# Criss-cross attention on one core: values projected before attention instead of x attended and then projected

**Profile.** One profiled execution on the slowest core, in us unless ns is written; L12 is line 12 of the kernel. 1 busy time (PEld: TensorE's weight loads), 2 busy tenths in 40 slices (PEclk: granted clock), 3 DMA queues, 4 the chain that ended last, 5 costly groups with the idle time before them and its releaser, 6 DMA issues.

```text
span 4907.0 us, 100698 instructions
## 1 busy us (share of the span) xinstructions
PE 4720.6 (96%) x31520; PEld 4034.3 (82%) x31520; DVE 2191.7 (45%) x3506; ACT 2066.1 (42%) x3687; POOL 1105.7 (23%) x548
## 2 busy tenths in 40 slices
PE   9999999999977999999999999999999999999999
PEld 6887787787774799599689869968986995997799
DVE  2666766666665432433333243343334334333432
ACT  3435445444443443444334344443434444343443
POOL 0313313322322132022112202301220230221123
PEclk9779779778868999999999999999999999999999
DMA  9559559559636676767767767776776767677676
GB/s 337 188 186 343 205 191 349 205 191 335 222 118 177 174 207 202 189 190 206 199 175 205 204 173 206 208 200 181 204 206 172 209 199 206 181 205 204 173 211 185
DMA packets 635731, 1021.02 MB, mean 208 GB/s; under 512 B 34496, under 2 KB 444736, under 8 KB 635712
## 3 DMA queue, kind: packets, MB, share of 16 engines
q1 hardware_dynamic: 635712, 1020.80, 68.9%
HBM read 662.06 MB, written 358.61 MB: 208 GB/s over the span
## 4 chain that ended last, share of the span: by engine, by line
PE 66%; DMA 1%; ACT 0%; POOL 0%; issue 0%; DVE 0%; SPq 0%; POOLq 0%; ACTq 0%; DVEq 0%
PE ps_b L914 34%; PE ps_b L898 15%; PE ps_b L875 13%; PE ps_b L888 5%; DMA probs<-col_probs 1%; POOL y L1089 0%; ACT y L990 0%; DMA gamma<-gamma_dram 0%; ACT y L970 0%; DVE y L1048 0%; ACT x_res L964 0%; DVE y L1038 0%; SPq L788 0%; SPq L806 0%; DVE w_lo L1020 0%
## 5 line engine op out<-in xcount | busy, mean ns | idle before, releaser
L914 PE MATMUL ps_b<-parts,w_hi 128*128 128x288 f32 x8192 | 1675.3, 299 | 6.1 <-ACT y L990 6.1
L914 PEld LDWEIGHTS ps_b<-parts,w_hi 128*128 128x128 f32 x8192 | 1318.9, 189 | 8.0 <-ACT y L990 8.0
L1089 POOL TENSOR_TENSOR y<-y,x_res 128x1152 f32 x256 | 679.0, 2652 | 2711.5 <-ACT y L990 2596.0
L914 PE MATMUL ps_b<-parts,w_lo 128*128 128x288 f32 x4096 | 1210.4, 296 | 0.0
L1048 DVE TENSOR_TENSOR y<-ps_b,y 128x576 f32 x512 | 387.9, 758 | 1488.2 <-PE ps_b L898 1488.2
L990 ACT ACTIVATE y<-ps_b,gamma_bv,gamma 128x288 f32 (+1 forms) x1024 | 606.1, 592 | 824.8 <-PE ps_b L914 798.3
L914 PEld LDWEIGHTS ps_b<-parts,w_lo 128*128 128x128 f32 x4096 | 775.5, 189 | 0.0
L898 PE MATMUL ps_b<-probs,xt_in 96*128 96x96 f32 x6144 | 750.7, 281 | 17.6 <-DVE y L1038 9.9
L898 PEld LDWEIGHTS ps_b<-probs,xt_in 96*128 96x128 f32 x6144 | 738.6, 198 | 20.8 <-issue 11.1
L980 ACT ACTIVATE parts<-y 128x576 fp32r (+1 forms) x512 | 351.6, 687 | 608.6 <-DVE y L1048 608.6
L251 PE MATMUL ps_a<-x_in,wkq 128*128 128x384 f32 x1536 | 574.6, 498 | 0.0
(11 more groups left out here) (52 smaller groups left out, 4109.1 us busy)
## 6 DMA issues: line engine op xcount, KB each, us to landing
xt_in<-x_t SPq DMA_DIRECT2D x384, 576.0 KB, 6.2
x_in<-x_dram SPq DMA_DIRECT2D x192, 768.0 KB, 7.8
x_t<-xt_out SPq DMA_DIRECT2D x192, 768.0 KB, 8.8
x_res<-x_dram SPq DMA_DIRECT2D x256, 576.0 KB, 5.5
out_dram<-y SPq DMA_DIRECT2D x256, 576.0 KB, 3.4
parts<-x_t SPq DMA_DIRECT2D x128, 576.0 KB, 4.3
row_probs<-p_row_out SPq DMA_DIRECT2D x96, 288.0 KB, 9.1
col_probs<-p_col_out SPq DMA_DIRECT2D x96, 288.0 KB, 9.2
```

The lines of the kernel that those rows point to most:

```text
L914: mm = nc.tensor.matmul(ps[:, CT + m, 0:UP], w[:, t, cols], v[p][:, t, :], start=(n == 0), stop=(n == 3 * CT - 1))
L1089: nc.gpsimd.tensor_tensor(part, part, x_res[p][:, :, :], ALU.add).then_inc(final_done, 1)
```

**Old kernel.**

| | before |
|---|---|
| time, median of 3 runs | 4899.39 us |
| span of the profiled execution | 4907.0 us |
| TensorE (PE) busy | 4720.6 us, 96% |
| VectorE (DVE) busy | 2191.7 us, 45% |
| ScalarE (ACT) busy | 2066.1 us, 42% |
| GpSimd (POOL) busy | 1105.7 us, 23% |
| DMA queue, bytes and share of 16 engines | 1020.80 MB, 68.9% |
| second stage starts | about 1,540 us into the span |

**Reference program.**

```python
q = einsum('oc,bchw->bohw', Wq, x) + bq
k = einsum('oc,bchw->bohw', Wk, x) + bk
v = einsum('oc,bchw->bohw', Wv, x) + bv
e_h = einsum('bchw,bcgw->bhwg', q, k)          # the diagonal is masked
e_w = einsum('bchw,bchv->bhwv', q, k)
attn = softmax(concatenate([e_h, e_w], -1), -1)
out_h = einsum('bcgw,bhwg->bchw', v, attn[..., :96])
out_w = einsum('bchv,bhwv->bchw', v, attn[..., 96:])
return gamma[0] * (out_h + out_w) + x
```

**Modification.** The first stage no longer transposes or stores x; its x blocks only project q and k. The second stage has for each image a values phase and an attention phase. In the values phase, x is loaded straight into the resident `y` in blocks of 4 image rows, split into high and low, and each tile of 128 pixels is the stationary operand against 512 moving columns of the split, gamma-scaled Wv, in the same three products; the result has pixels in partitions and goes, with the bias added, to `v_t` in DRAM. In the attention phase, 24 row units and 24 column units of 4 lines load `v_t` and probabilities through 3 slots, and each runs 16 products of 128 channels (stationary) by 96 pixels (moving) into one half of PSUM; VectorE adds them onto `y`, which already holds x. Three row units come first, then the columns, then the other rows. Most output blocks are stored during the next image's values phase. The transposes of attended columns, the copies around them, the affine step on ScalarE, the add on GpSimd and the second load of x are gone.

```diff
-    attention_weights(nc, x, wkq_t, bias_kq, ident, diag, x_t, row_probs, col_probs)
-    attend_and_project(nc, x, wv_t, bv, gamma, ident, x_t, row_probs, col_probs, out)
+    attention_weights(nc, x, wkq_t, bias_kq, ident, diag, row_probs, col_probs)
+    project_and_attend(nc, x, wv_t, bv, gamma, ident, v_t, row_probs, col_probs, out)
...
-                for g in range(G - 1):
-                    turn(g)
-
                 pe.wait_ge(kq_kept[bank], FROM + used)
...
-                turn(G - 1)
...
-    R = 3
+    R = 4
     UP = R * W
...
+    NS = 3
+    EARLY = NS
+    NU = 2 * NB
...
+            def values(b, i2, p):
+                pe.wait_ge(lo_done[p], BASE + b * (NB // 2) + i2 + 1)
+                for j in range(G):
+                    bank = bank_of(p, j)
+
+                    pe.wait_ge(v_kept, BASE + b * TILES + i2 * ROT + bank - ROT + 1)
+                    pe.wait_ge(att_kept, BASE + b * NU * 2 - (2 if bank < CT else 0))
+                    n = 0
                     for t in range(CT):
...
+                        for xs, w in ((x_hi, w_hi), (x_hi, w_lo), (x_lo, w_hi)):
+                            mm = nc.tensor.matmul(ps[:, bank, 0:C], xs[p][:, t, j * P:(j + 1) * P], w[:, t, :],
+                                                  start=(n == 0), stop=(n == 3 * CT - 1))
+                            n += 1
+                    mm.then_inc(v_mm, 1)
+
+            def unit(b, s, k, hf, used):
+                pe.wait_ge(unit_in[k], BASE + (b * (NU // NS) + used + 1) * 32)
                 for t in range(CT):
+                    if t % 2 == 0:
+
+                        pe.wait_ge(att_kept, BASE + (b * NU + s - 2) * 2 + t // 2 + 1)
                     for r in range(R):
...
+                        mm = nc.tensor.matmul(ps[:, hf * CT + t, r * W:(r + 1) * W],
+                                              vt_in[k][:, r, t * P:(t + 1) * P], probs[k][:, r, :],
                                               start=True, stop=True)
...
+            def slot_free(b, s):
+
+                sp.wait_ge(att_mm, BASE + (b * NU + s - NS + 1) * 2)
...
+            def low(b, i2, p):
+                dve.wait_ge(hi_done[p], BASE + b * (NB // 2) + i2 + 1)
+                nc.vector.tensor_tensor(x_lo[p], pixels(0, CT, i2 * 2 + p), x_hi[p].bitcast(F32),
+                                        ALU.subtract).then_inc(lo_done[p], 1)
+
+            def keep(b, i2, p):
+                dve.wait_ge(v_stored[p], BASE + (b * (NB // 2) + i2) * 16)
+                for j in range(G):
+                    bank = bank_of(p, j)
+                    dve.wait_ge(v_mm, BASE + b * TILES + i2 * ROT + bank + 1)
+                    nc.vector.tensor_tensor(vt_out[p][:, j, :], ps[:, bank, 0:C], bias[:, :],
+                                            ALU.add).then_inc(v_kept, 1)
+
+            def add(b, s, hf, place, u, flat):
+                for t in range(0, CT, 2):
+                    dve.wait_ge(att_mm, BASE + (b * NU + s) * 2 + t // 2 + 1)
+                    part = place(t, t + 2, u)
+                    got = ps[:, hf * CT + t:hf * CT + t + 2, 0:UP]
+                    if not flat:
+                        got = got.rearrange("p t (w h) -> p t h w", w=R)
+                    nc.vector.tensor_tensor(part, got, part, ALU.add).then_inc(att_kept, 1)
```

More of the change, by code:

```diff
@@ L56, in attention_weights @@
     PER = CH // R
[L57 removed]
+    assert H == W and CH * NCH == H and HALF * 2 == BODIES
     with ExitStack() as ctx:
@@ L373, in x_block @@
                 bank = k % 2
[L375 to L383, removed]
+                if softmax:
+                    softmax()
                 act.wait_ge(kq_done[k], FROM + b * BODIES + i + 1)
@@ L597, in exp_body @@
                     for k in range(SLOTS):
-                        x_block(b, i, k, lambda j: sums(c, i * SLOTS + k, j))
+                        for j in range(2):
+                            sums(c, i * SLOTS + k, j)
                 loop(dve, HALF, exp_body)
@@ L673, in _, with project_and_attend @@
             loop(pool, B, image)
-def attend_and_project(nc, x, wv_t, bv_d, gamma_d, ident_d, x_t, row_probs, col_probs, out):
+def project_and_attend(nc, x, wv_t, bv_d, gamma_d, ident_d, v_t, row_probs, col_probs, out):
     B, C, H, W = x.shape
     CT = C // P
-    R = 3
+    R = 4
     UP = R * W
[L681 to L685, removed]
+    NB = H // R
+    G = UP // P
+    TILES = NB * G
+    ROT = 2 * G
+    NS = 3
+    EARLY = NS
+    NU = 2 * NB
+    SIX = 6
+    OS = 8
+    LAG = 6
+    assert H == W and UP == G * P and NB % OS == 0 and NB % SIX == 0 and NU % SIX == 0
+    assert NB - EARLY == LAG // 2 * SIX + NS and NS * R * C <= 4 * CT * UP and B > 1
     with ExitStack() as ctx:
@@ L698, in attend_and_project @@
         y = sb("y", [P, CT, H * W])
-        probs = [sb(f"probs{p}", [H, R, W]) for p in range(SLOTS)]
-        x_res = [sb(f"x_res{p}", [P, CT, UP]) for p in range(2)]
+        probs = [sb(f"probs{k}", [H, R, W]) for k in range(NS)]
+        vt_out = [sb(f"vt_out{p}", [P, G, C]) for p in range(2)]
+        w_hi = sb("w_hi", [P, CT, C], F32R)
+        w_lo = sb("w_lo", [P, CT, C], F32R)
+        bias = sb("bias", [P, C])
         parts = sb("parts", [P, 4 * CT * UP], F32R)
@@ L705, in part @@
             return parts[:, j * CT * UP:(j + 1) * CT * UP].rearrange("p (t n) -> p t n", t=CT)
[L706 to L720, removed]
+        x_hi, x_lo = [part(0), part(2)], [part(1), part(3)]
+        vt_in = [parts[0:H, k * R * C:(k + 1) * R * C].bitcast(F32).rearrange("s (r c) -> s r c", r=R)
+                 for k in range(NS)]
+        w_raw = y[:, CT - 1, H * W - CT * C:H * W].rearrange("p (t o) -> p t o", t=CT)
+        scratch = y[:, CT - 2, H * W - 2 * BANK:H * W]
+        bv_cols = scratch[:, 0:C].rearrange("p (t m) -> p t m", t=CT)
+        ident = scratch[:, C:C + P]
+        bv = scratch[:, C + P:C + P + CT]
+        gamma = scratch[:, C + P + CT:C + P + CT + 1]
         ps = ctx.enter_context(nc.psum_tensor("ps_b", [P, 8, BANK], F32))
@@ L725, in attend_and_project @@
         params_in = ctx.enter_context(nc.semaphore("params_in"))
-        ident_in = ctx.enter_context(nc.semaphore("ident_in"))
+        w_scaled = ctx.enter_context(nc.semaphore("w_scaled"))
         w_split = ctx.enter_context(nc.semaphore("w_split"))
[L728 to L738, removed]
+        bv_spread = ctx.enter_context(nc.semaphore("bv_spread"))
+        bias_mm = ctx.enter_context(nc.semaphore("bias_mm"))
+        bias_done = ctx.enter_context(nc.semaphore("bias_done"))
+        x_loaded = [sem(f"x_loaded{p}") for p in range(2)]
         hi_done = [sem(f"hi_done{p}") for p in range(2)]
         lo_done = [sem(f"lo_done{p}") for p in range(2)]
[L741 to L746, removed]
+        v_mm = sem("v_mm")
+        v_kept = sem("v_kept")
+        v_stored = [sem(f"v_stored{p}") for p in range(2)]
+        unit_in = [sem(f"unit_in{k}") for k in range(NS)]
+        att_mm = sem("att_mm")
+        att_kept = sem("att_kept")
+        out_stored = [sem(f"out_stored{k}") for k in range(OS)]
+        BASE = 8
         def apart(eng):
@@ L754, in loop, with pixels, columns, bank_of @@
                 body(i)
[L756 to L779, removed]
+        def pixels(t0, t1, i):
+            return y[:, t0:t1, bass.ds(i * UP, UP)]
+        def columns(t0, t1, u):
+            return y[:, t0:t1, :].rearrange("p t (h w) -> p t h w", h=H)[:, :, :, bass.ds(u * R, R)]
+        def bank_of(p, j):
+            return p * G + j
+        def slot(j):
+            return j % NS
+        def half(j):
+            return (EARLY + j) % 2
         block = ctx.enter_context(nc.Block())
@@ L854, in _ @@
-            load_cols(0, 0, 0, 0)
-            sp.dma_start(ident[:, :], ident_d[0:H, 0:H]).then_inc(ident_in, 16)
-            sp.dma_start(w_raw, wv_t.rearrange("(t p) o -> p t o", p=P)).then_inc(params_in, 16)
-            sp.dma_start(bv[:, :], bv_d).then_inc(params_in, 16)
-            sp.dma_start(gamma[:, :], gamma_d).then_inc(params_in, 16)
-            for k in range(1, SLOTS):
-                load_cols(0, k, 0, k)
-            if B > 1:
-                loop(sp, B - 1, lambda b: image(b, True))
@@ new lines, in step @@
+            def step(b, o, j, after, stores, loads):
+                i = o * OS + j
+                if loads:
+                    if after:
+                        out_left(b - 1, o + (j + 2) // OS, (j + 2) % OS)
+                    sp.wait_ge(hi_done[j % 2], BASE + b * (NB // 2) + o * (OS // 2) + j // 2 + 1)
+                    apart(sp)
+                    load_x(b, i + 2, j % 2)
+                if after and stores:
+                    store_out(b - 1, i + LAG, (j + LAG) % OS, i + LAG + NB + 1)
+                store_v(b, i, o * (OS // 2) + j // 2, j % 2)
@@ new lines, in attend @@
+            def attend(b, more):
+                for k in range(NS):
+                    sp.wait_ge(v_stored[k % 2], BASE + (b * (NB // 2) + k // 2 + 1) * 16)
+                    apart(sp)
```

(117 more changed lines are left out.)

288 lines of the change are left out of this document (55 added, 233 removed).

**Effect.** Run time went up by 15.0%.

The kernel after takes 5636.56 us (median of 4 runs, 5632.99 to 5638.41) against 4899.7 us for the kernel before: a ratio of 1.150, 95% interval 1.148 to 1.151. It is slower by 737 us, where 320 us less were forecast. Medians and ranges in this document are of all runs of a kernel; the ratios leave out runs that lie more than 1.5% above the fastest of the same kernel.

The account below looks back on a forecast made before the run. DMA was taken to bound the first stage's x phases, TensorE the second stage, with attention close to its transfers. 4,899 less 150 (first stage) and 165 net (130 projection, 145 attention, 110 given back): about 4,580 us, range 4,400 to 4,740.

Parts of the forecast that it names:

- The first stage: x phases: without the 151 MB store of transposed x, image 0 loses about 50 us, later ones 10 to 30; 150 taken.
- the better of the two cases: Seven later x phases: TensorE does not fall to half clock and become the limit, so each loses 30 us, not 10.
- The projection: Second stage: same columns in 6,912 matmuls of 512, 222 ns each instead of 12,288 at 136 ns; 130 us less.
- The attention: Second stage: column attention, about 885 us, becomes a second row attention at 120 ns an instruction, 740 us; 145 us less.
- The transfers: Attention phase: with three slots it runs close to its transfers, 270 GB/s needed against 255 to 290 at most.
- The 110 us that I had given back: Second stage: 14 us an image lost to near-limit transfers and to refilling at an image's two phase borders.
- The adds: VectorE in the attention: adds, 758 ns for 576 elements in the kernel before, stay below TensorE.
- The way to the other side that I named: Attention bound by transfers and latency under 220 GB/s, 45 us an image more; first stage gains 60; 4,930 us; slower 0.05.

Follow-up runs that it names:

- a bridge of nothing else: Kernel after, plus 46 unused fp32 products of the attention's narrow form (96 rows, 96 columns) an image between values and attention; 4902.14 us, one run.

**Why the prediction was wrong.**

The kernel was 737 us slower because its attention matmuls, 12,288 instructions, ran at the half TensorE clock (granted clock 0.50): 213 ns each instead of the 120 ns that I had counted, 1,143 us in all. The forecast was 4,580 us, the measured time 5,637 us; the rest of the sum was near the mark or on the good side.

- **The first stage, forecast 150 us less, gave 221 us.** It no longer transposes and stores x, and the second stage started at 1306 us instead of 1527 us. I had counted 50 us for the first image, and 10 to 30 for each later one, by whether TensorE keeps the full clock while x passes through. The energies of the first image start 36 us earlier (73.1 us instead of 109.6), and each later image gives about 27 us more; the clock in those phases was mostly full (1.00 and 0.85 in two windows). So the better of the two cases nearly came true. Sign and mechanism were right, the size too small.
- **The projection, forecast 222 ns for a matmul of 512 columns, took 226 ns** at clock 1.00. The price was right, though not by its working: 16 ns over the columns' share of the old 120 ns makes 229 and not 222, and the gain 83 us and not 130. Measured, it is about 106 us.
- **The attention, forecast 120 ns an instruction, took 213 ns.** This is the step that failed. The 120 ns came from the row phase of the kernel before, where the same products stood between wide projection matmuls at clock 1.00. I moved that price to a phase in which nothing else runs on TensorE. There, at each image's border, TensorE stands about 9.7 us for the attention's first loads, which are issued only after the last values; the granted clock falls to 0.50, and 300 us of attention without a gap do not raise it.
- **Why it fell and stayed.** Filling the standstill with 48 useless matmuls an image took the kernel from 5,637 to 4,903 us; with products of the attention's own narrow form it was 4,902 us. So the short products hold the full clock, and the standstill is what loses it. They cannot win it back: four wide matmuls scattered in every unit left it at 0.50 (6,287 us), 30 in one go brought it to 1.00 until the next wait, and the attention's own products with 384 moving columns instead of 96 had it back within the first unit. The short moving operand is what fails to raise it. The Trainium skill, in "TensorE: Matmul & The Clock Gate", section "What's actually happening", says that the low clock is the default and activity releases it, and in "Loop structure matters more than you think" that back-to-back matmuls stay warm. The first agrees with these traces only in part: 30 wide matmuls released the clock, 300 us of narrow ones with TensorE 100% busy did not. The second agrees for a clock that was high to begin with: the narrow ones held 1.00 for 100 us after a filled standstill.
- **The transfers, forecast as nearly the limit of the attention,** were not the limit of the kernel as it was (DMA share 0.59 at half clock). They became it once the clock was held: share 1.01 at 244 GB/s, below the 255 to 290 that I had worked out. The 110 us that I had given back for them and for the borders of an image were nearly used up by TensorE's waits at the borders alone, 75.5 and 25.9 us. The transfers also had an effect that I had not thought of: with the standstill filled, one late load, a TensorE wait of 2.09 us behind an output store, cost the clock for the rest of an image's rows. Taking the output stores out of the attention brought 4,903 down to 4,650 us.
- **The adds,** 958 ns for 768 elements, stayed off the path, as forecast.
- **The way to the other side that I named,** attention bound wholly by transfers at 4,930 us (a sum that holds only if its 45 us an image stand in place of the 14 given back), was the wrong one. The right one was in the rows that I had chosen myself: the energies of the first stage, short fp32 products too, ran at clock 0.50 with TensorE busy for 20 us of 20. I used that row for the first stage and not for the second.

With the clock held through the attention (48 useless matmuls at each border to it, one wide matmul a unit, the output stores moved behind the attention's last load) the kernel took 4,545 us, ratio 0.926 to the kernel before. The gain that I forecast is there; the change as made loses it all, and 737 us more, to the clock.

**What to carry to other kernels.**

The price of a matmul belongs to the clock of the phase that it was read in: before moving it to another phase, look at the granted clock where such matmuls run alone. A standstill of TensorE can cost far more than its length if short matmuls follow it (here 9.7 us cost the full clock of 300 us and more); fill it, even with useless work, or let work with long moving operands follow. (No run here tried the other way out, to issue the loads behind it earlier.) Where a stage runs close to its transfers, a little extra TensorE work per step can be cheaper than the small waits that it replaces.

**What the runs showed of the hardware.**

- The granted clock has a memory: the same stream of fp32 products with 96 moving columns ran for 100 us at 1.00 and for 300 us at 0.50 with TensorE busy throughout, by what had come before it. The instruction took 105 ns (a bridge of nothing else) and 213 ns.
- Waits of 9.7, 2.09, 1.03, 0.86 and 0.79 us in that stream lost the clock. Others, of 1.02 and 0.69 us, did not, so the length alone does not decide it.
- TensorE's half clock is seen in no busy share: both TensorE and its weight loads show 300.00 of 300 us at 0.50, and 98.03 and 95.05 of 100 us at 1.00. Only the granted clock, and the mean of an instruction, tell it.
- Loads of values and probabilities into 96 partitions filled the DMA engines (share 1.01) at 243 to 244 GB/s; with x, values and output moving in the values phase the share was 0.91 at 288 GB/s, and while an output store passed between loads, 1.06 to 1.07 at 395 to 405 GB/s. So GB/s divided by share in one phase, as the prediction did it, does not give the most that another phase can move.
